# First stage of a two-layer block: sequence normalisation, receptance and alpha divided anew among VectorE, ScalarE, GpSimd and TensorE

## The edit

Seven things change in the first stage.

- The first normalisation of quarters 2 and 3 goes from VectorE to ScalarE (`own_norm`).
- The sum of x and xn goes from GpSimd to ScalarE, by groups (`with_norm`: x * (rstd + 1) - mean * rstd); VectorE makes the small columns for it.
- Receptance takes its mixed input no longer from GpSimd: TensorE multiplies the current and the previous tokens by two scaled weights (`mr * Wr` and `Wr - mr * Wr`) and adds both in PSUM, two products in place of one.
- Key, value and receptance have a signal each, and TensorE makes receptance earlier in its round.
- Both first quarters are normalised ahead of the constants, the statistics of quarter 3 come after the first mixed input, and the order of the roots on GpSimd follows.
- ScalarE starts the first group's transposed copies ahead of the second group's second normalisation.
- Alpha of sequence two is made in four groups, their subtraction and exponential inside the loop, and the sum over tokens no longer waits for the last mixer output to be added.

```diff
-ROOTS = ([("x", 0), ("x", 1), ("xn", 0), ("x", 2), ("xn", 1), ("x", 3), ("xn", 2), ("xn", 3), ("slots", 0)]
+ROOTS = ([("x", 0), ("x", 1), ("xn", 0), ("xn", 1), ("x", 2), ("x", 3), ("xn", 2), ("xn", 3), ("slots", 0)]
...
 # GpSimd, difference(i)
-                    pool.wait_ge(mixr_ready, i - 1)
                 nc.gpsimd.tensor_tensor(dif[i % 2], XT[:, b, o + 1:o + 1 + GW], XT[:, b, o:o + GW],
                                         ALU.subtract).then_inc(dif_ready, 1)
-                nc.gpsimd.tensor_tensor(mixed[i % 2][2], dif[i % 2], co["mr"].broadcast_to([P, GW]), ALU.mult).then_inc(pool_step, 1)
...
-                nc.gpsimd.tensor_tensor(mixed[i % 2][2], mixed[i % 2][2], XT[:, b, o:o + GW], ALU.add).then_inc(mixr_ready, 1)
...
-                    nc.gpsimd.tensor_tensor(ACC[:, quarter(q), :], ACC[:, quarter(q), :], XN[:, quarter(q), 0:C],
-                                            ALU.add).then_inc(xn_added, 1)
...
 # TensorE
+            def mix_r(i):
...
+                mm(bank[6], WR2[0], XT[:, b, o + 1:o + 1 + GW], start=True, stop=False)
+                mm(bank[6], WR2[1], XT[:, b, o:o + GW], start=False, stop=True).then_inc(r_mm, 1)
+            def key_value(i):
+                pe.wait_ge(mix_ready, i + 1)
+                if i >= 1:
+                    pe.wait_ge(k_used, i)
+                mm(bank[4], m0["Wk"], mixed[i % 2][0], start=True, stop=True).then_inc(k_ready, 1)
+                if i >= 1:
+                    pe.wait_ge(v_used, i)
+                mm(bank[5], m0["Wv"], mixed[i % 2][1], start=True, stop=True).then_inc(v_ready, 1)
...
                 if 1 <= g <= NG:
+                    hidden(g - 1)
+                    mix_r(g - 1)
                 if g >= 2:
+                    logits(g - 2)
                 if 1 <= g <= NG:
-                    for j, w in enumerate(("Wk", "Wv", "Wr")):
-                        last = mm(bank[4 + j], m0[w], mixed[i % 2][j], start=True, stop=True)
-                    last.then_inc(kvr_ready, 1)
+                    key_value(g - 1)
                 if g >= 2:
+                    mixed_out(g - 2)
-            meet(pe, 1)
...
+                    if b == 1 and t % TG == 0:
+                        pe.wait_ge(alpha_ready, 2 + t // TG)
...
 # ScalarE
+            def own_norm(g):
...
+                    last = A(XN[:, t, 0:C], ACC[:, t, :], ACT.Identity, bias=NB[:, t:t + 1], scale=RS1[:, t:t + 1])
...
+            def with_norm(g):
...
+                    last = A(ACC[:, t, :], ACC[:, t, :], ACT.Identity, bias=NB[:, t:t + 1], scale=R1P[:, t:t + 1])
...
 # VectorE
-            norm_step(0)
+            for q in range(2):
+                statistics("x", q, ACC, LN_EPS)
+            for q in range(2):
+                x_columns(q)
+                first_norm("x", q, ACC)
             constants()
-            norm_step(1)
+            statistics("x", 2, ACC, LN_EPS)
...
+                if g >= GB + 3:
+                    alpha_start(g - GB - 2)
...
-                if g in (1, 2):
-                    norm_step(g + 1)
+                if g == 1:
+                    statistics("x", 3, ACC, LN_EPS)
+                    x_columns(2)
+                if g == 2:
+                    x_columns(3)
...
-            alpha_start(1)
-            alpha_finish(1)
+            for n in range(1, 1 + NG - GB):
+                alpha_finish(n)
```

More of the change, by code:

```diff
@@ L156, in build @@
         R2 = sb("R2", [P, 2048])
-        mixed = [[BIG[:, o + 512 * j:o + 512 * j + 512] for j in range(3)], [R2[:, 512 * j:512 * j + 512] for j in range(3)]]
-        assert o + 1536 <= 4 * NTOK
+        mixed = [[BIG[:, o + 512 * j:o + 512 * j + 512] for j in range(2)], [R2[:, 512 * j:512 * j + 512] for j in range(2)]]
+        WR2 = [R2[:, 1024 + P * j:1024 + P * j + P] for j in range(2)]
+        assert o + 1024 <= 4 * NTOK
+        R1P = sb("R1P", [P, NT])
         V8 = sb("V8", [P, NT, 8])
@@ L200, in wait, with alpha_tiles @@
                 self.eng.wait_ge(self.s, self.n)
-        def batch(b):
-            return slice(b * NT // B, (b + 1) * NT // B)
+        def alpha_tiles(n):
+            return slice(0, GB * TG) if n == 0 else slice((GB + n - 1) * TG, (GB + n) * TG)
         block = ctx.enter_context(nc.Block())
@@ L498, in _ @@
             nc.gpsimd.memset(FT[:, :, :], 0.0).then_inc(pool_step, 1)
-            pool.wait_ge(pool_step, 4)
+            pool.wait_ge(pool_step, 2)
             nc.gpsimd.memset(FT[:, :, C + 1:C + 2], -1.0).then_inc(pool_step, 1)
             pool.wait_ge(ld_small, 16 * 6)
-            pool.wait_ge(pool_step, 5)
+            pool.wait_ge(pool_step, 3)
             def fill(n):
@@ L526, in expert_rows @@
                 if q < 2:
-                    pool.wait_ge(xn_quarter, 4 + q + 1)
+                    pool.wait_ge(xn_quarter, 2 + q + 1)
                 else:
@@ L608, in transposes, with hidden, logits, mixed_out @@
                 return last
+            def mix_r(i):
+                pe.wait_ge(xt_ready, i + 1)
+                if i == 0:
+                    pe.wait_ge(wr_ready, 2)
+                if i >= 1:
+                    pe.wait_ge(r_ready, i)
+                b, o = i // GB, (i % GB) * GW
+                mm(bank[6], WR2[0], XT[:, b, o + 1:o + 1 + GW], start=True, stop=False)
[5 more added lines that the diff above has]
+                mm(bank[4], m0["Wk"], mixed[i % 2][0], start=True, stop=True).then_inc(k_ready, 1)
+                if i >= 1:
+                    pe.wait_ge(v_used, i)
+                mm(bank[5], m0["Wv"], mixed[i % 2][1], start=True, stop=True).then_inc(v_ready, 1)
+            def hidden(i):
+                pe.wait_ge(xnTs_ready, i + 1)
+                if i == 0:
+                    pe.wait_ge(pre_ready, 1)
+                if i >= 1:
+                    pe.wait_ge(h_ready, i)
+                mm(bank[2][0:64, :], m0["w1a"], xnT[i % 2], start=True, stop=True).then_inc(h1_ready, 1)
+            def logits(i):
+                pe.wait_ge(h_ready, i + 1)
+                if i == 0:
+                    pe.wait_ge(col_ready, 3)
+                if i >= 1:
+                    pe.wait_ge(logit_used, i)
+                for t in range(TG):
+                    last = mm(bank[3][:, t * 64:(t + 1) * 64], hT[i % 2][:, t * P:(t + 1) * P], W2S[:, :],
+                              start=True, stop=True)
+                last.then_inc(logit_ready, 1)
+            def mixed_out(i):
+                pe.wait_ge(rw_ready, i + 1)
+                if i >= 1:
+                    pe.wait_ge(y_used, i)
+                for t in range(TG):
+                    last = mm(bank4[7][:, t, :], rw[i % 2][:, t * P:(t + 1) * P], m0["Wo"], start=True, stop=True)
+                last.then_inc(y_ready, 1)
             pe.wait_ge(ld_m0, 16)
-            pe.wait_ge(col_ready, 2)
-            mm(bank[2][0:64, 0:1], m0["w1b"], col_t[:, 3:4], start=True, stop=True).then_inc(pre_mm, 1)
             for g in range(NG + 2):
@@ L623, in _ @@
                     transposes(bank[1], XN[:, g * TG:(g + 1) * TG, :]).then_inc(xnT_ready, 1)
+                if g == 0:
+                    pe.wait_ge(col_ready, 2)
+                    mm(bank[2][0:64, 0:1], m0["w1b"], col_t[:, 3:4], start=True, stop=True).then_inc(pre_mm, 1)
                 if 1 <= g <= NG:
[L625 to L630, removed]
@@ L631, in _ @@
-                    mm(bank[2][0:64, :], m0["w1a"], xnT[i % 2], start=True, stop=True).then_inc(h1_ready, 1)
-                if g >= 2:
[L633 to L642, removed]
@@ L653, in _ @@
-                if g >= 2:
[L654 to L660, removed]
-            meet(pe, 1)
+                    hidden(g - 1)
+                    mix_r(g - 1)
+                if g >= 2:
+                    logits(g - 2)
@@ L663, in _ @@
+                if 1 <= g <= NG:
+                    key_value(g - 1)
+                if g >= 2:
+                    mixed_out(g - 2)
+            pe.wait_ge(xt_ready, NG)
+            pe.wait_ge(xnTs_ready, NG)
+            pe.wait_ge(h_ready, NG)
+            pe.wait_ge(logit_used, NG)
             for b in range(B):
-                pe.wait_ge(alpha_ready, b + 1)
                 for t in range(NT // B):
                     n = b * (NT // B) + t
+                    if n == 0:
+                        pe.wait_ge(alpha_ready, 1)
+                    if b == 1 and t % TG == 0:
+                        pe.wait_ge(alpha_ready, 2 + t // TG)
@@ L997, in _, with tiles @@
             A(col_t[:, 2:3], ro["tau"], ACT.Abs).then_inc(act_pre, 1)
+            def tiles(g):
+                return range(g * TG, (g + 1) * TG)
+            def own_norm(g):
+                if g * TG % QT == 0:
+                    act.wait_ge(nbx_ready, g * TG // QT + 1)
+                for t in tiles(g):
+                    last = A(XN[:, t, 0:C], ACC[:, t, :], ACT.Identity, bias=NB[:, t:t + 1], scale=RS1[:, t:t + 1])
+                last.then_inc(xn_act, 1)
             def second_norm(g):
@@ L1001, in second_norm, with exponentials @@
```

(80 more changed lines are left out.)

27 lines of the change are left out of this document (8 added, 19 removed).

## What the kernel has to compute

```
x  = input;  xn = layernorm(x)
# RWKV mixer on xn
xt = layernorm(xn) * ln_w + ln_b;  x_prev = xt shifted by one token
K  = (xt * mk + x_prev * (1 - mk)) @ Wk.T        # V, R likewise with mv, mr; R through a sigmoid
S  = scan over tokens: state = state * sigmoid(decay) + K
y  = (R * (S * exp(first) + K) * V) @ Wo.T
# slots on xn
h  = gelu([xn, slot_mean] @ w1 + b1)
logits = (h @ w2 + b2) / (|tau| + 0.1)           # 64 slots
alpha  = softmax over the 8 largest logits, 0 elsewhere
slot_input = sum over tokens of alpha * xn;  denom = sum over tokens of alpha
...                                               # a small slot network, then alpha @ slot values
x  = x + (xn + y) + slots
...                                               # second layer, not touched
```

## The kernel as it stood

| what | before |
|---|---|
| median of three runs | 795.38 us |
| profiled execution: its time, its span | 796.43 us, 794.6 us |
| mean granted TensorE clock, share of full speed | 0.895 |
| first 104 us: busy VectorE / TensorE / GpSimd / ScalarE | 90.42 / 64.77 / 55.53 / 37.87 us |
| 47 to 90 us: busy VectorE / TensorE / GpSimd / ScalarE | 41.60 / 36.34 / 26.23 / 16.18 us |
| granted clock, 36 to 47 us and 47 to 90 us | 0.69, 0.88 |

### Profiler output for the unedited kernel

How to read it: one execution, slowest core, us unless ns; L and a number is a source line. 1 busy time by engine, 2 the same in 40 slices (tenths; PEclk the granted TensorE clock), 3 DMA queues, 4 the chain that set the end, 5 groups by cost and what they waited for, 6 DMA issues and landing times.

```text
span 794.6 us, 16707 instructions
## 1 busy us (share of the span) xinstructions
PE 631.4 (79%) x5346; PEld 451.7 (57%) x5346; DVE 542.6 (68%) x1507; ACT 464.6 (58%) x1184; POOL 421.0 (53%) x385
## 2 busy tenths in 40 slices
PE   0588866878596388989877888898999999999950
PEld 0344454755353255656555665654566699999950
DVE  6989973764976478998898889856555444434328
ACT  2533303366487489978977898974342365565530
POOL 4875100490277789988987777755000055555430
PEclk9888976577788779998999999999999999999985
DMA  8053200000034985554445860002000022222239
GB/s 284 24 119 81 54 28 0 0 1 0 11 113 144 214 190 92 93 78 59 68 76 87 111 98 2 2 2 106 1 0 1 21 70 70 73 69 69 73 90 271
DMA packets 77796, 58.53 MB, mean 74 GB/s; under 512 B 6688, under 2 KB 73760, under 8 KB 77472
## 3 DMA queue, kind: packets, MB, share of 16 engines
q1 hardware_dynamic: 73312, 48.69, 27.9%
q0 software_dynamic: 4416, 8.99, 4.0%
HBM read 34.82 MB, written 22.83 MB: 73 GB/s over the span
## 4 chain that ended last, share of the span: by engine, by line
PE 27%; ACT 15%; DVE 13%; issue 8%; DMA 4%; POOL 1%; DVEq 1%; SPq 0%; POOLq 0%; ACTq 0%
ACT SM L1210 8%; PE PS L979 5%; PE PS L987 5%; DVE PS L1747 4%; DMA y_by_choice<-BIG,DSTI 3%; PE PS L958 3%; DVE NM L1751 3%; PE PS L919 3%; PE PS L920 3%; ACT SM L1221 2%; PE PS L895 2%; DVE ACC L1849 2%; ACT BIG L1203 2%; DVE RC L1760 1%; PE PS L966 1%
## 5 line engine op out<-in xcount | busy, mean ns | idle before, releaser
L1210 ACT ACTIVATE SM<-PS,NM 128x128 f32<-128x128 f32 x512 | 148.6, 387 | 42.4 <-DVE NM L1751 42.3
L598 POOL DMA_INDIRECT y_by_choice<-BIG,DSTI x72 | 69.3, 962 | 149.0 <-DVE BIG L1843 137.1
L579 POOL TENSOR_TENSOR SM<-SM,M 128x512 f32<-128x512 f32 x77 | 97.8, 1275 | 24.2 <-ACT SM L1221 23.3
L468 POOL TENSOR_TENSOR RS<-VE,MH 128x8 f32<-128x8 f32 (+1 forms) x25 | 41.4, 1660 | 108.2 <-DVE VE L1318 71.7
L1280 ACT ACTIVATE BIG<-PS,CO 128x256 f32<-128x256 f32 x144 | 63.7, 474 | 54.0 <-PE PS L979 54.0
L1751 DVE TENSOR_REDUCE NM<-PS 128x4 f32<-128x512 f32 x128 | 88.1, 689 | 3.4
L1747 DVE COPY_PREDICATED PS<-M,PS 128x512 f32<-128x512 uint32 x120 | 82.5, 687 | 5.2 <-PE PS L857 3.2
L547 POOL DMA_INDIRECT x_sorted<-BIG,PJI x64 | 67.5, 1055 | 29.6 <-issue 28.7
L1221 ACT COPY SM<-PS 128x512 f32<-128x512 f32 x128 | 80.1, 627 | 0.4 <-PE PS L867 0.2
L579 POOL TENSOR_TENSOR R<-SM,M 128x512 f32<-128x512 f32 x51 | 65.6, 1292 | 15.3 <-ACT SM L1221 14.9
L867 PE MATMUL PS<-M,SM 128*128 128x128 f32 x512 | 73.0, 288 | 0.0
(11 more groups left out here) (291 smaller groups left out, 1317.9 us busy)
## 6 DMA issues: line engine op xcount, KB each, us to landing
x_sorted<-SM SPq DMA_DIRECT2D x7, 715.0 KB, 6.0
BIG<-x_sorted SPq DMA_DIRECT2D x37, 130.0 KB, 2.2
BIG<-y_by_choice SPq DMA_DIRECT2D x16, 256.0 KB, 5.2
BIG<-k_parts SPq DMA_DIRECT2D x28, 144.0 KB
q_parts<-SM SPq DMA_DIRECT2D x8, 384.0 KB, 2.6
k_parts<-R SPq DMA_DIRECT2D x8, 384.0 KB, 3.2
BIG<-q_parts SPq DMA_DIRECT2D x32, 96.0 KB
BIG<-k_parts SPq DMA_DIRECT2D x32, 96.0 KB
```

The costliest lines, as they stand in the source:

```text
L579: nc.gpsimd.tensor_tensor(PC4[i % RT], PT4[i % RT], m2["maskcur"].unsqueeze(1).broadcast_to([P, HQ, P]), ALU.mult).then_inc(pc_ready, 1)
L598: pool.indirect_dma_start(y_dram, bass.IndirectOffsetOnAxis(ap=DSTI[:, t:t + 1], axis=0), YB[t], None).then_inc(y_sent[t], 16)
L1210: last = A(P4[i % R3][:, h, :], PSQ[i % 2][:, h, P:2 * P], ACT.Exp, bias=NM[:, i % 2, h:h + 1])
```

## On the chip

The kernel needs nearly the same time, 0.43% more.

The changed kernel takes 797.11 us (median of 17 runs, 793.95 to 803.48), the kernel before 794.40 us (17 runs, 792.93 to 798.37) on the same chip. The ratio is 1.0043, with a 95% interval of 1.0026 to 1.0061: 3.4 us slower, 2.1 to 4.8 us. Differences of whole times are taken from such ratios throughout; the two medians differ by 2.7 us.

The account below looks back on a forecast made before the run. VectorE was taken to bound the first stage, with what follows shifting with it; -0.5 - 2.5 - 2.5 + 0.5 = -5 us gave 790.4 us, between 785 and 795.5 us.

Parts of the forecast that it names:

- I take what follows to shift with it: After VectorE reads the summed slots at 117.93 us: everything later was taken to shift with the first stage's end.
- The gate: VectorE's third mixed input at 44.50 us, behind GpSimd's second fill: order unchanged, little won before it, -0.5 us.
- The rounds behind the gate: First-stage rounds after the third mixed input: shorter where GpSimd ran beside VectorE, 2 to 3 us won, summed as -2.5 us.
- The tail: First stage's end: alpha by groups, 4 token sums instead of 16 behind the last alpha; 2.5 of 3.86 us wait won.
- Small columns, scaled weights and smaller alphas: Added work in the first stage, four smaller alphas among it: a cost of about 0.5 us.
- The strongest way to slower: TensorE paces six rounds, half-clock products half as long again, 1.5 us more each: 799 us; slower overall had chance 0.08.

## Afterwards

### Why the prediction was wrong: the step that carried the gain to the end

**The cause.** The change makes TensorE's program 33 instructions longer, and this alone, put into the kernel before, cost 3.9 us, where the first layer wins 2.3. The kernel before with 33 already fulfilled waits put into TensorE's program, and nothing else, took 797.92 us (median; the kernel before beside it 795.09), a ratio of 1.0049 (1.0028 to 1.0070): 3.9 us slower, 2.2 to 5.6. TensorE's first transposes did not start later for it (18.25 against 18.52 us). The changed kernel is 3.4 us slower (2.1 to 4.8). The other way round, the changed kernel with 223 more waits, which with its own 33 complete one packet of 256 instructions, came down from a ratio of 1.0043 to 1.0012.

**How it costs, as far as it was found.** Where TensorE's instructions are refilled, a packet of 16 KB shares the DMA engines with the kernel's transfers. In the expert loop before, that packet came at 724.9 us, near the end; in the changed kernel, with 33 more instructions ahead of the loop, it comes at 675.8 us. One scatter then lands after 3.6 us where it was 2.2, because two of its 32 packets run only from 677.0 us on, as the instruction packet ends; the following ones land after 2.5, and one of the two in each pass now runs inside the load of the next block. The passes keep 3.73 us, but the scatters' slack is gone: the chain of waits changes from TensorE's products to scatter, addition, scatter. When GpSimd stops for 2.12 us, as it does at the same pass in both kernels, the three passes around it take 12.62 us where they took 11.42. This splits the eight whole kernels of which a trace was taken (the two, and six variants of them) cleanly: 11.4 to 11.9 us in the four with the late packet, 12.4 to 13.0 in the four with the early one. The Trainium skill says on its page "Runtime: NRT & Kernel Launch", in "Instruction fetch mechanics", that instructions come in blocks of 16 KiB, 256 instructions each, by a DMA queue of the sequencer's own, and that the cost of crossing from one block to the next is mostly hidden. The trace agrees on the block (38 packets, 0.62 MB, on TensorE's queue); hidden it is not here, as the 33 waits show.

**The step that failed** is "I take what follows to shift with it", the first sentence's rule for carrying a gain at the end of the first stage (read at 117.93 us) to the end of the kernel. The first layer, run alone, was 2.3 us shorter with the change (156.05 against 158.38 us), not the 5 us that the prediction added up. In the whole kernel nothing of it was left: an unchanged loop some 500 us later lost 2.2 us in the trace, 1.2 of them in the three passes around GpSimd's stop, by the number of instructions ahead of it.

**The terms, one by one.**

- The gate (VectorE's third mixed input, behind GpSimd's second fill), -0.5 us, on the ground that this fill waits for the DMA of the first: right in its mechanism. VectorE's normalisations left, and its wait at the gate grew from 2.41 to 5.06 us, so that gain did become idle time. The size was not settled: 1.03 us in the first pair of traces, but over eight traces the third mixed input starts at 43.38 to 44.50 us with the old first layer and at 43.47 to 43.79 with the new one.
- The rounds behind the gate, -2.5 us, because VectorE would no longer run beside GpSimd: the mechanism came (a mixed input fell from 1197 to 746 ns), the time did not, 0.25 us in the pair (61.68 to 63.90 us over four traces with the old rounds, 61.05 to 62.81 over six with the new). The receptance products, placed first, stand between TensorE's mixer output and the logits that VectorE waits for, 1.92 us of them in each round. This closes a cycle of 8.71 us between the two engines. The prediction compared TensorE's busy time with VectorE's 8 us per round and called it close; what sets the pace is the order in which TensorE serves VectorE.
- The tail, -2.5 us, by alpha in groups: right, 2.24 us from the last accumulation to the read of the slots. The tail's change put alone into the kernel before measured a ratio of 0.9997 (0.9980 to 1.0014); its trace won 0.97 us there, which this interval neither shows at the end nor excludes.
- Small columns, scaled weights and smaller alphas, +0.5 us: not measured by themselves.
- The strongest way to slower, TensorE as pace-maker at half clock with 799 us, is near in time and wrong in kind: from 61 to 90 us the granted clock was 1.00, the 2.4 GHz level, where before it was 0.89 in one trace and 1.00 in the three others with the old rounds. Its price was low as well: the three products took 2.81 us at a granted clock of 1.00 (at 85.58 us) and 4.77 us at 0.59 (at 39.75 us), 70% more and not half as much again.

**What stays open.** The gain of 2.3 us and the cost of 3.9 add up to 1.6 us slower; 3.4 was measured. The intervals (2.2 to 5.6, and 2.1 to 4.8) leave room for it. Of the 3.9 us that 33 waits cost, the passes around GpSimd's stop show 1.5 us (12.95 against 11.42); the rest was not located. In the pair of traces those passes account for more than the whole 1.25 us between them. TensorE's other refills move with the 33 instructions too (37 packets before, 38 with them), and what that costs ahead of the loop was not separated. The changed kernel with its refills moved back is not faster than the kernel before (0.9993 to 1.0031); its 223 waits may have cost part of the gain, since its tail took 9.36 us in place of 8.13.

Two stretches in which the lead over the trace of the kernel before shrinks were seen and not explained. Between the first residual and 250 us it falls by 0.5 to 1.7 us in each of the five traced kernels with the new first layer, and by 0.1 us in the kernel before with the 33 waits. Around 540 us it falls by 1.6 to 2.8 us in all seven traces, the one with the 33 waits and the old first layer (1.7 us) among them, so that this one is no effect of the new first layer: from 535 to 545 us the granted clock was 1.00 in the trace of the kernel before, and 0.68 to 0.83 in the five others that are at the same point of the program then. That the clock is the reason was not shown.

### What to carry to other kernels

Before a gain in an early stage is carried to the end, look at the later loops for chains that have almost no slack, and ask what moves them: here it was the place of an instruction refill, which every added instruction ahead of it shifts. A change of half a per cent or less should be timed beside a kernel that has only its program length, and nothing of its work. A gain of one or two microseconds that one pair of traces shows should be held against further traces: here the same old first layer ended its residual at 157.80 us in one and at 155.35 in another. And where two engines alternate, count the cycle from one's release to the other's, not the busy time of each: a product that is put first is put ahead of what the other waits for.

### What the runs showed of the hardware

- An instruction packet of 16 KB (0.02 MB on its queue, 0.8% of the DMA engines between 670 and 680 us) delayed one scatter's landing from 2.2 to 3.6 us: 30 of its 32 packets ran beside it, the last two as it ended. The later scatters stayed at 2.5 us for the rest of the passes looked at; one of the two in each pass then ran inside the load of the next block (684.49 to 685.18 us, the load 684.05 to 685.02), where ahead of the packet it ran as the load began. What would part them again was not tried.
- A wait on TensorE that is already fulfilled is not free: 223 of them moved the first transposes from 14.88 to 25.39 us, and 256 to 29.04, which is 0.11 us for each of the 33 that the second has more.
- GpSimd stops for 2.12 us in place of 0.52 once in the loop, at the same pass in the kernel before, in the changed one and in the one with 33 waits. What it waits for the profile does not name.
